# A two-layer transformer kernel: attention weights turned by the host, score stacks of 48 rows in two row blocks, and one half of the scratch writes on GpSimd's queue

## The edit

- The host hands Wq, Wk and Wv over already transposed (`turned_qkv`), and Wo transposed and padded (`turned_o`). The transposes on TensorE, their waits, and GpSimd's padding are gone; ScalarE and VectorE split the weights straight from SBUF.
- The host packs the conditioning vectors and the small vectors of the second layer into one array each, so that 4 loads on SyncE's queue become 1, and 10 loads on GpSimd's queue become 1.
- The scratch tensors have 48 rows per head instead of 32; a part that is needed twice is written twice. A unit's stack is two blocks of partitions, 0 to 47 and 64 to 111, with two heads each; the maxima are rows 48 and 49 of each block. `QS` is no longer cleared, and `KS` is filled with -1 by VectorE at the start instead of by GpSimd later.
- The score matmuls use 48 and 50 rows and alternate between the row blocks, in an order that has TensorE wait once for its own matmul in each unit and kind.
- Half 1 is written to scratch from GpSimd's queue, ahead of its splits of the first weights. SyncE's queue waits for it at unit 5, ScalarE at unit 8.

```diff
@@ -78,8 +78,8 @@
             return ctx.enter_context(nc.semaphore(name))
 
 
-        q_scr = nc.dram_tensor("q_scr", [2 * D, T], F32, kind="Internal").ap()
-        k_scr = nc.dram_tensor("k_scr", [2 * D, T], F32, kind="Internal").ap()
+        q_scr = nc.dram_tensor("q_scr", [3 * D, T], F32, kind="Internal").ap()
+        k_scr = nc.dram_tensor("k_scr", [3 * D, T], F32, kind="Internal").ap()
         mod_scr = nc.dram_tensor("mod_scr", [B, 3 * D], F32, kind="Internal").ap()
         cw_scr = nc.dram_tensor("cw_scr", [NE, T], F32, kind="Internal").ap()
 
...
@@ -255,6 +256,21 @@
                 hi_, lo_ = (x.rearrange("p (k m j) -> p k m j", k=KC, m=4) for x in (hi_, lo_))
             return raw, hi_, lo_
 
+        def to_scratch(eng, h):
+
+            hs = slice(h * HALF, (h + 1) * HALF)
+            for j, scr in enumerate((q_scr, k_scr)):
+                v = scr.rearrange("(c q r) t -> c r q t", c=KC, r=3)
+                twice, once = ((0, 3, 2), 1) if j == 0 else ((0, 2, 1), 2)
+                eng.wait_ge(act_qk, 2 * h + j + 1)
+                for c in range(KC):
+                    src = QKH[:, 2 * j + c, :].bitcast(F32)
+                    eng.dma_start(v[c, slice(*twice), :, hs].rearrange("r q t -> q r t"),
+                                  src.unsqueeze(1).to_broadcast([P, 2, HALF])).then_inc(scr_w[h], 16)
+                eng.wait_ge(dve_qk, 2 * h + j + 1)
+                for c in range(KC):
+                    eng.dma_start(v[c, once, :, hs], QKL[:, 2 * j + c, :].bitcast(F32)).then_inc(scr_w[h], 16)
+
         block = ctx.enter_context(nc.Block())
 
         @block.sync
@@ -268,14 +284,12 @@
                 sp.dma_start(wmod[n][:, :, cols], a[f"L{n}_wmod"].rearrange("(k p) n -> p k n", p=P)[:, :, cols]).then_inc(done, 16)
 
             load_x(0)
-            with nc.allow_non_contiguous_dma(reason="conditioning vectors, feature-major"):
-                for n in range(2):
-                    for k in range(KC):
-                        sp.dma_start(cT[:, n, k, :], a[f"L{n}_c"][:, k * P:(k + 1) * P].rearrange("b p -> p b")).then_inc(ld_c, 16)
+            sp.dma_start(cT[:].rearrange("p n k b -> p (n k b)"), a["conditions"]).then_inc(ld_c, 16)
             load_wmod(0, slice(0, 2 * D), ld_wmod[0])
-            for w, name in enumerate(("Wq", "Wk", "Wv", "Wo")):
-                sp.dma_start(W0RAW[:, w], a[f"L0_attn_{name}"].rearrange("(k p) d -> p k d", p=P)).then_inc(ld_w0[w], 16)
+            for w in range(3):
+                sp.dma_start(W0RAW[:, w], a["turned_qkv"][w].rearrange("(k p) d -> p k d", p=P)).then_inc(ld_w0[w], 16)
             load_x(1)
+            sp.dma_start(WOP, a["turned_o"]).then_inc(ld_w0[3], 16)
             load_wmod(0, slice(2 * D, 6 * D), ld_wmod[1])
 
             def load_unit(n, w1, w3, w2):
@@ -297,44 +311,28 @@
             for u in range(2):
                 load_shared(u)
 
-            def parts_to_scratch(scr, hd, src, part, h, j, done, n):
-
-                v = scr.rearrange("(c h r p) t -> c r h p t", c=KC, r=2, p=hd)
-                sp.wait_ge(done, n)
-                for c in range(KC):
-                    sp.dma_start(v[c, part, :, :, h * HALF:(h + 1) * HALF], src[:, 2 * j + c, :].bitcast(F32)).then_inc(scr_w, 16)
-
-            def stack(scr, hd, first, dst, heads, b, done):
-
-                v = scr.rearrange("(h r) t -> r h t", r=2 * hd)[:, heads, b * S:(b + 1) * S]
-                sp.dma_start(dst[first * hd:(first + 2) * hd].bitcast(F32), v).then_inc(done, 16)
-                r = 2 * hd * (1 - first)
-                sp.dma_start(dst[r:r + hd].bitcast(F32), v[0:hd]).then_inc(done, 16)
-
-            def to_scratch(h):
-                for j, scr in enumerate((q_scr, k_scr)):
-                    parts_to_scratch(scr, HD0, QKH, 0, h, j, act_qk, 2 * h + j + 1)
-                    parts_to_scratch(scr, HD0, QKL, 1, h, j, dve_qk, 2 * h + j + 1)
-
             def load_stack(u):
 
-                b, heads = u // 4, slice(4 * (u % 4), 4 * (u % 4) + 4)
+                b, quad = u // 4, u % 4
                 if u >= 4:
                     sp.wait_ge(pe_st, u - 3)
-                for first, scr, dst in ((0, q_scr, QS), (1, k_scr, KS)):
-                    stack(scr, HD0, first, dst[:, u % 4], heads, b, stk[u % 4])
-
-            to_scratch(0)
-            sp.wait_ge(scr_w, 16 * 8)
-            sp.wait_ge(consts, 9)
+                for scr, dst in ((q_scr, QS), (k_scr, KS)):
+                    v = scr.rearrange("(h r) t -> r h t", r=3 * HD0)
+                    for x in range(2):
+                        sp.dma_start(dst[64 * x:64 * x + 3 * HD0, u % 4].bitcast(F32),
+                                     v[:, 4 * quad + 2 * x:4 * quad + 2 * x + 2, b * S:(b + 1) * S]).then_inc(stk[u % 4], 16)
+
+            to_scratch(sp, 0)
+            sp.wait_ge(scr_w[0], 16 * 8)
+            sp.wait_ge(dve_ks, 1)
             for u in range(4):
                 load_stack(u)
-            to_scratch(1)
-            sp.wait_ge(scr_w, 16 * 16)
             for u in range(16):
-                for row, done, r0 in ((96, act_mh, 0), (97, dve_mr, 32)):
+                if u == 5:
+                    sp.wait_ge(scr_w[1], 16 * 8)
+                for row, done, r0 in ((48, act_mh, 0), (49, dve_mr, 32)):
                     sp.wait_ge(done, u + 1)
-                    sp.dma_start(QS[row:row + 1, u % 4].bitcast(F32), MRS[r0:r0 + 4, u % 2, :].bitcast(F32)).then_inc(mx_w[u % 2], 16)
+                    sp.dma_start(QS[row:row + 65:64, u % 4].bitcast(F32), MRS[r0:r0 + 4, u % 2, :].bitcast(F32)).then_inc(mx_w[u % 2], 16)
                 if 1 <= u < 13:
                     load_stack(u + 3)
                 if 2 <= u < 4:
@@ -435,14 +433,7 @@
             g.settle()
             pool.tensor_copy(identb[:], ident[:]).then_inc(consts, 1)
 
-            g.link(pool.memset(WOP, 0.0))
-            pool.wait_ge(ld_w0[3], 16)
-            pool.tensor_copy(WOP[:, :, :, 0:HD0], W0RAW[:, 3].rearrange("p k (x d) -> p k x d", d=HD0)).then_inc(pool_wo, 1)
-
-            pool.memset(QS[:].bitcast(F32), 0.0).then_inc(consts, 1)
-            g.link(pool.memset(KS[:].bitcast(F32), 0.0))
-            pool.memset(KS[96:98].bitcast(F32), -1.0).then_inc(consts, 2)
-            pool.wait_ge(consts, 9)
+            pool.wait_ge(consts, 6)
 
             def split(hi, lo, raw):
 
@@ -458,16 +449,12 @@
                     w = slice(UC * k, UC * (k + 1))
                     split(WFH[:, w], WFL[:, w], RAW[:, k % 2, 0:UC])
 
+            to_scratch(pool, 1)
             mixture(0)
 
             pool.dma_start(wmod[1], a["L1_wmod"].rearrange("(k p) n -> p k n", p=P)).then_inc(ld_wmod[2], 16)
             pool.dma_start(WR[:], a["L0_ffn_w_router"].rearrange("(k p) e -> p k e", p=P)).then_inc(ld_wr, 16)
-            with nc.allow_non_contiguous_dma(reason="small vectors, feature-major"):
-                for dst, name in ((lnG, "ln_gamma"), (lnB, "ln_beta")):
-                    pool.dma_start(dst[:], a[f"L1_attn_{name}"].rearrange("(c p) -> p c", p=P)).then_inc(ld_vec, 16)
-                for dst, name in ((gnG, "gn_gamma"), (gnB, "gn_beta"), (b1, "b1"), (b2, "b2")):
-                    for i in range(NL):
-                        pool.dma_start(dst[:, i, :], a[f"L1_attn_{name}"][i].rearrange("(c p) -> p c", p=P)).then_inc(ld_vec, 16)
+            pool.dma_start(vec[:], a["vectors"]).then_inc(ld_vec, 16)
 
             pool.wait_ge(dve_z, 16)
             pool.memset(CWB, 1.0 / (TOPK + 1)).then_inc(pool_br, 1)
@@ -507,11 +494,11 @@
             inverse_root(1)
         @block.scalar
         def _(act):
-            act.wait_ge(ld_c, 16 * 2 * KC)
+            act.wait_ge(ld_c, 16)
             act.activation(cS[:], cT[:], ACT.Silu).then_inc(act_c, 1)
-            def weight_hi(w, b):
-                act.wait_ge(pe_wt, w + 1)
-                act.copy(WAH[:, w].rearrange("p k d -> p (k d)"), bank(b)).then_inc(act_wt, 1)
+            def weight_hi(w):
+                act.wait_ge(ld_w0[min(w, 3)], 16)
+                act.copy(WAH[:, w], W0RAW[:, w] if w < 3 else WOP[:, 2 * w - 6:2 * w - 4]).then_inc(act_wt, 1)
 
             def modulated_hi(n, cj, sj, h, v, b0=6):
 
@@ -530,7 +517,7 @@
                 for j in range(2):
                     act.wait_ge(pe_qk, 2 * h + j + 1)
                     if h:
-                        act.wait_ge(scr_w, 16 * 8 * h)
+                        act.wait_ge(scr_w[0], 16 * 8)
                     act.copy(QKH[:, 2 * j:2 * j + 2, :].rearrange("p a t -> p (a t)"), bank(2 * j, 2)).then_inc(act_qk, 1)
 
             def values(h):
@@ -541,17 +528,18 @@
                     ins = act.copy(V[:, t0:t0 + 2, :, 0:HD0], bank(4 + k).rearrange("p (t h d) -> p t h d", t=2, h=NH0))
                 ins.then_inc(act_v, 1)
 
+            for w in range(2):
+                weight_hi(w)
             act.wait_ge(dve_mod, 1)
             modulated_hi(0, CA, SA, 0, 1)
-            for w in range(3):
-                weight_hi(w, w)
+            weight_hi(2)
```

(146 more changed lines are left out.)

5 lines of the change are left out of this document (removed).

## The program it belongs to

```python
# L0: NH = 16 heads of hd = 16; B = 4, T = 256, D = 256
mod = (_silu(L0_c) @ L0_wmod).reshape(L0_c.shape[0], 6, 1, -1)
sa, ca, ga, sb, cb, gb = (mod[:, 0], mod[:, 1], mod[:, 2], mod[:, 3], mod[:, 4], mod[:, 5])
...
h = _layernorm(x, axis=-1) * (1 + ca) + sa
q = (x @ Wq.T).reshape(B, T, NH, hd).transpose(0, 2, 1, 3)
k = (x @ Wk.T).reshape(B, T, NH, hd).transpose(0, 2, 1, 3)
v = (x @ Wv.T).reshape(B, T, NH, hd).transpose(0, 2, 1, 3)
att = jnp.einsum('bhtd,bhsd->bhts', q, k) / jnp.sqrt(jnp.asarray(hd, x.dtype))
att = att + jnp.triu(jnp.full((T, T), neg, dtype=att.dtype), k=1)
w = jax.nn.softmax(att, axis=-1)
z = jnp.einsum('bhts,bhsd->bhtd', w, v).transpose(0, 2, 1, 3).reshape(B, T, D)
x = x + ga * (z @ Wo.T)
...
```

## Baseline

| | us |
|---|---|
| median of 3 runs (732.12 to 734.4) | 732.79 |
| the profiled execution's own time | 730.39 |
| its span | 728.6 |

### Its profile

How to read it: one execution, slowest core, us unless ns; L and a number is a source line. 1 busy time by engine, 2 the same in 40 slices (tenths; PEclk the granted TensorE clock), 3 DMA queues, 4 the chain that set the end, 5 groups by cost and what they waited for, 6 DMA issues and landing times.

```text
span 728.6 us, 10122 instructions
## 1 busy us (share of the span) xinstructions
PE 623.8 (86%) x3652; PEld 505.1 (69%) x3665; DVE 470.2 (65%) x923; ACT 297.4 (41%) x492; POOL 80.2 (11%) x77
## 2 busy tenths in 40 slices
PE   4577879988489999999968976899899689978994
PEld 3466667757368888888857755788776578866873
DVE  6625365633768776767788776535657653588985
ACT  0431434541244221314435432556553265576443
POOL 6600160008400000000011000000000010000000
PEclk9695899998599999999989976899995679999999
DMA  8065583111001434434422200001200000010001
GB/s 245 16 162 141 125 185 87 48 35 55 0 2 52 140 98 119 117 99 131 105 108 68 70 14 0 30 16 44 87 30 31 0 1 1 0 58 0 1 1 58
DMA packets 44820, 46.98 MB, mean 64 GB/s; under 512 B 6613, under 2 KB 35941, under 8 KB 44649
## 3 DMA queue, kind: packets, MB, share of 16 engines
q1 hardware_dynamic: 44152, 44.80, 21.9%
q0 software_dynamic: 624, 1.61, 0.7%
HBM read 40.94 MB, written 5.32 MB: 63 GB/s over the span
## 4 chain that ended last, share of the span: by engine, by line
PE 68%; DVE 13%; ACT 6%; DMA 5%; issue 4%; SPq 3%; POOL 0%; ACTq 0%; DVEq 0%; POOLq 0%
PE PS L1767 10%; PE PS L1769 10%; PE PS L1768 10%; PE PS L1773 7%; PE PS L1777 6%; PE PS L1774 6%; PE PS L2169 4%; DMA k_scr<-QKL 2%; PE PS L2181 2%; SPq L305 2%; PE PS L2205 2%; PE PS L2108 1%; DMA QS<-MRS 1%; PE PS L2195 1%; PE PS L1869 1%
## 5 line engine op out<-in xcount | busy, mean ns | idle before, releaser
L1767 PE MATMUL PS<-HH,WFH 128*128 128x512 f32 x236 | 93.4, 396 | 0.0
L1768 PE MATMUL PS<-HL,WFH 128*128 128x512 f32 x236 | 92.7, 393 | 0.0
L1769 PE MATMUL PS<-HH,WFL 128*128 128x512 f32 x236 | 92.6, 392 | 0.0
L1773 PE MATMUL PS<-QKH,WFH 128*128 128x512 f32 x144 | 56.8, 395 | 5.4 <-ACT QKH L756 2.4
L1774 PE MATMUL PS<-QKH,WFL 128*128 128x512 f32 x144 | 56.4, 391 | 0.0
L493 POOL TENSOR_SCALAR pw<-mvh 128x4 f32<-128x4 f32 x12 | 5.2, 434 | 441.8 <-DVE mvh L1310 441.8
L1767 PEld LDWEIGHTS PS<-HH,WFH 128*128 128x128 f32 x236 | 45.0, 191 | 9.5
L1768 PEld LDWEIGHTS PS<-HL,WFH 128*128 128x128 f32 x236 | 44.9, 190 | 9.5
L1769 PEld LDWEIGHTS PS<-HH,WFL 128*128 128x128 f32 x236 | 44.7, 190 | 9.6
L1777 PE MATMUL PS<-QKL,WFH 128*128 128x512 f32 x144 | 45.3, 396 | 3.3 <-DVE QKL L1300 2.6
L1408 DVE TENSOR_TENSOR WT<-PS,DT 128x384 f32<-128x384 f32 x64 | 33.1, 552 | 20.3 <-PE PS L2169 14.6
(11 more groups left out here) (293 smaller groups left out, 1551.2 us busy)
## 6 DMA issues: line engine op xcount, KB each, us to landing
RES<-cw_scr SPq DMA_DIRECT2D x32, 256.0 KB, 3.3
RAW<-in_L_ffn_we SPq DMA_DIRECT2D x48, 128.0 KB, 2.2
RAW<-in_L_attn_W SPq DMA_DIRECT2D x16, 256.0 KB, 2.8
QS<-q_scr SPq DMA_DIRECT2D x16, 128.0 KB, 2.8
KS<-k_scr SPq DMA_DIRECT2D x16, 128.0 KB, 3.5
RAW<-in_L_ffn_ws SPq DMA_DIRECT2D x12, 128.0 KB, 6.0
DT<-in_L_wmod POOLq DMA_DIRECT2D x1, 1536.0 KB, 8.2
DT<-in_decay SPq DMA_DIRECT2D x1, 1536.0 KB, 6.6
```

The lines of the kernel that those rows point to most:

```text
L1767: pe.matmul(dst, wh, xh, start=start, stop=False, skip_group_check=True)
L1768: pe.matmul(dst, wh, xl, start=False, stop=False, skip_group_check=True)
L1769: return pe.matmul(dst, wl, xh, start=False, stop=stop, skip_group_check=True)
L1773: pe.matmul(dst, wh, xh, start=start, stop=False, skip_group_check=True)
```

## Expected

The first attention was taken as bound by a chain of waits through the first projection, DRAM scratch and maxima rows, not by TensorE's work. 12 - 5 + 15 - 3 + 4 + 3 = 26 us off gave 707 us, range 696 to 720.

## Measured

The kernel now needs 2.8% less time.

| | before | after |
|---|---|---|
| median (us) | 732.45 (731.01 to 734.4, 4 runs) | 712.56 (710.79 to 724.2, 4 runs) |
| profiled execution, its span | 730.39, 728.6 | 710.79, 709.0 |

The ratio after to before is 0.9722 with a 95% interval of 0.9662 to 0.9781: faster, by 19.9 us between the medians. The run of 724.2 us had a lower granted clock (0.888 against 0.906 to 0.910 in the other three) and is left out of the ratio. The changed program ran on two more chips: 715.64 against 734.85 us (0.9732, 0.9695 to 0.9769) and 716.30 against 732.71 us (0.9718, 0.9602 to 0.9833).

A forecast was written before the change was run, and what follows sets the result against it.

The forecast's parts named there:

- First projection: First stage of the first attention: no memsets beside VectorE, fewer tiny loads and weights ready sooner take off 12 us.
- VectorE's 16-column operation held beside GpSimd's two memsets: First stage: without the memsets the operation takes about 0.2 us instead of 6.75 us, 6.5 us off.
- fewer small loads: First stage: three fewer tiny loads ahead of the modulation weights give 1.5 us.
- weights that are ready sooner: First stage: the projection no longer waits for turned weights, its rounded products overlap with the casts, about 4 us off.
- Scratch of half 0: Scratch writes on the chain: growing from 2 to 3 MB at 160 to 200 GB/s costs 5 us.
- Half 1 off the chain: Between stack loads and first maxima row: writes on GpSimd's queue take 15 us off the chain, about 3 us given back.
- The feared case: GpSimd's queue: 3 MB at 50 GB/s take 63 us, unit 8's stack waits until 101 us, 736 us; chance of slower 0.03.
- Attention loop: Loop over 16 units: packed small vectors take off 4 us, overlapping score products 3 us.
- score products that overlap in two row blocks: Attention loop: if they overlap, perhaps 0.2 us off in each of 16 units, 3 us.
- packed small vectors: Attention loop: one packed load instead of 4-byte pieces on GpSimd's queue, where a maxima row lands in 6.95 us, 4 us off.
- Behind the last exponential nothing changed: After the first attention: what lies behind it does not change.

## Looking back

### Why the sum was right within its range, and three of its terms wrong

The prediction was 707 us (696 to 720), a gain of 26 us; measured were 712.56 us and 19.9 us. It was a sum of four terms: 12 us from a shorter first projection, 5 us lost on a larger half 0, 12 us net from taking half 1's scratch writes out of SyncE's queue, and 7 us from the attention loop. The traces give 12.5, a gain of 1.8, none and none shown. So the total fell into the range partly by luck: one term was too low by 6.8 us, two were too high by 12 and by up to 7 us.

**Main cause.** Two things carry the gain. The first projection ends 12.5 us sooner (first q cast at 19.1 instead of 31.6 us). And the scratch writes, which grew by half, run with the DMA engines nine tenths busy at 350 to 420 GB/s instead of half busy at 200, so that half 0 lands 14.3 us sooner (32.3 instead of 46.6 us). What is there at that landing is there at the first exponential: 60.0 instead of 74.4 us (73.5 in a second trace of the kernel before). With the destination of the writes in 8 groups that don't fold into 128 rows, the kernel took 729.25 us, 0.993 of the kernel before: with 3 MB at the old rate, and four more transfers per half, half 0 landed at 38.5 us, 6.2 us later than in the changed kernel, and the first exponential came at 68.9 us, 8.9 us later than there and 5.5 us sooner than before. Its attention loop took 89.5 us in the trace instead of 78.9 to 83.8, with the granted clock at half up to 92 us. So the early projection without the new rate keeps some 5 us of the gain.

**First projection, forecast 12 us, measured 12.5.** The forecast took 6.5 us for VectorE's 16-column operation held beside GpSimd's two memsets, 1.5 us for fewer small loads and 4 us for weights that are ready sooner. In the trace, modulation starts at 11.91 us instead of 18.66. It also waits for TensorE's transposes of the input, which end at about 13.4 us before and 11.8 us after, so about 5.2 us (18.66 less 13.44) are the memsets' and 1.5 us the earlier start of TensorE's work, which the forecast gave to the loads. With memsets put back one of them held the operation for 3.42 us and the first exponential came 1.8 us later; by the time (0.9725 of the kernel before, against 0.9718 to 0.9732 without) that is too little to see, so that the 5.2 us rest on the two traces. The rest, 5.8 us, lies between modulation and the q cast: with the weight splits back in their old order the q cast came 3.6 to 3.9 us later and the kernel took 0.981 of the kernel before instead of 0.972 (with overlapping intervals, so that this too rests on the trace); the other 2 us are not located. The Trainium skill, "SBUF — State Buffer", section "Who interferes with whom", has VectorE and GpSimd share a port pair that one of them holds for its whole instruction, where VectorE runs in a 2-port mode, which a `tensor_scalar` like this one can enter; the trace agrees (6.75 us beside two memsets, 0.17 without).

**Scratch of half 0, forecast 5 us lost, measured 1.8 us gained.** The forecast added 1 MB at the old rate, 160 to 200 GB/s. The stretch it took 160 GB/s from (47 to 70 us) holds the stack loads and half 1; half 0's writes ran at about 200 GB/s. The profile had a sign against taking that rate over: the engines were only half busy while these writes ran alone. The Trainium skill, "DMA: Bandwidth & Descriptors", section "Why a DMA increments its semaphore by 16 and not by 1", says that a transfer is spread over the largest number of engines up to 16 that divides the slowest dimension of both sides. Before, that dimension of the destination was the 8 head groups; after, it is 128 rows. The runs agree with it: half busy and 200 GB/s with 8, nine tenths busy and about 380 with 128, and half busy and 200 again with the heads padded in DRAM, so that the destination is 8 groups again.

**Half 1 off the chain, forecast 12 us net, measured none.** This is the step that failed worst. The forecast took the 15 us off that stood on the chain of waits between the stack loads and the first maxima row (issues from 54.36 us on and a 9.34 us wait for the last write), less 3 us given back, as if nothing ran beside them. Before:

```profile
51.52 0.39 PE L1862 MATMUL PS<-mask_ts,identb 128*128 128x512 bf16 x1 [4.06 <-DMA KS<-k_scr]
...
57.23 4.88 PE L1806 MATMUL PS<-cS,WT 128*128 128x4 f32 x32
...
71.77 0.58 PE L1889 MATMUL PS<-mask_st,identb 128*128 128x256 bf16 x2 [1.93 <-DMA QS<-MRS]
```

and after:

```profile
36.75 0.39 PE L1864 MATMUL PS<-mask_ts,identb 128*128 128x512 bf16 x1 [1.22 <-DMA KS<-k_scr]
...
43.81 6.82 PE L1797 MATMUL PS<-cS,WT 128*128 128x4 f32 x32
...
57.57 0.63 PE L1896 MATMUL PS<-mask_st,identb 128*128 128x256 bf16 x2
```

From the first scores to the first transposed scores TensorE has its own serial line of four score groups, each waiting for VectorE's maxima, and 32 modulation products. It took 18.3 us before, and the wait for half 1 stood out by 1.93 us only. After, the line takes 20.8 us: scores 1 wait 2.9 us for a stack that comes beside the half 1 writes, and the granted clock is at 1.2 GHz from about 40 us on, so that the 32 products take 6.82 instead of 4.88 us. With half 1 back on SyncE's queue, its wait ahead of the maxima rows, and GpSimd's splits of the expert weights held back until q and k are split, the kernel took 715.65 us against 715.64 on the same chip: half 1 was there at 50.15 us, and TensorE came to the first transposed scores at about 57 us, straight from its own products. What the writes on GpSimd's queue do bring is an order: they keep the weight splits away from VectorE. With half 1 back on SyncE's queue and the splits free to run early, half 0 landed 4.0 us later and the kernel took 721.09 us (0.9815 of the kernel before instead of 0.972, intervals overlapping). The feared case, GpSimd's queue writing at 50 GB/s, did not come. While it wrote, beside the stack loads, the changed kernel moved 393 GB/s:

```profile
40.00:44.00 4.00, 2.90 (x15) 2.01 (x15) 4.00 (x4) 0.00 (x0) 3.92 (x3) 0.50 1.03 393
```

**Attention loop, forecast 7 us, none shown.** The forecast was 3 us for score products that overlap in two row blocks and 4 us for packed small vectors. The spacing of steady units did not shrink. VectorE's maxima, before and then after:

```profile
118.83 0.68 DVE MX L1135
...
123.85 0.68 DVE MX L1135
```

```profile
102.26 0.68 DVE MX L1126
...
107.31 0.68 DVE MX L1126
```

That is 5.02 and 5.05 us. Products of the two row blocks do overlap:

```profile
104.75 0.18 PEld L1870 LDWEIGHTS PS<-KS,QS 48*128 48x128 f32 x1 [0.21 <-issue]
104.75 0.32 PE L1870 MATMUL PS<-KS,QS 48*128 48x128 f32 x1
...
104.75 0.39 PE L1874 MATMUL PS<-KS,QS 48*128 48x256 f32 x1
```

The eight take 0.86 us (104.75 to 105.61) instead of 1.00 (111.09 to 112.09), but 0.21 us of idle time stand ahead of them that weren't there before, and the sum is no better. The Trainium skill, "TensorEngine Tiling (Array Packing)", section "Key Properties", says that a change of tiling mode drains TensorE; the trace agrees, with that gap between the 128-row mask products and the 48-row ones. The packed vectors are not settled: with the ten loads of 4-byte pieces back the kernel took 0.9821 of the kernel before instead of 0.972, with overlapping intervals, and the loop 1.4 us more. First to last exponential took 80.7 and 83.7 us in two traces of the kernel before, and 78.9, 83.8 and 83.8 us in three of the changed one, so 82 us on average in both. Behind the last exponential nothing changed, as forecast: 573.5 and 570.4 us before, 570.1, 572.9 and 570.2 us after.

**What stays open.** Up to the first exponential 13.5 to 14.5 us of the gain are located. The medians differ by 16 to 20 us on three chips. The few us between are not located; executions of one program differ by 5 us behind the first exponential, and one trace can't place them.

### What to carry to other kernels

A wait on the chain of waits is worth only the time by which it ends behind the next thing that was ready: read the idle time ahead of the waiting instruction (here 1.93 us of a 9.34 us wait), and what else that engine still had to do. DMA engines half busy at a flat rate can point to the shape of a transfer and not to its bytes: try an outer dimension like the 128 rows here in place of the 8 groups, and look whether dimensions fold. Before GpSimd gets long memsets or splits, look which VectorE operations they will stand beside.

### What was unexpected of the hardware

- A destination of 8 groups of 16 rows moved at 200 GB/s with the engines half busy, one of 128 rows at about 380 GB/s. In this kernel that was about 15 us by the ratios (0.993 with the first against 0.9718 to 0.9732 with the second), four more issues per half and a longer stretch at half clock included.
- A 16-column VectorE operation took 3.42 us beside one GpSimd memset of 3.51 us, and 6.75 us beside two. In both kernels the second memset followed the first without a wait and started 3.45 us after it; why it held the operation in the one and not in the other is not shown. The copy from PSUM just before it took its usual 0.17 us although the memset had begun (11.67 us, the memset at 11.64).
- The granted clock came back to full within 64 to 68 us in one execution of the changed kernel and within 72 to 76 us in another, with the same program and the first exponential within 0.01 us; the last exponential came 4.9 us later in the second.
